# Routing of head 0: value gates of batch 0 stay in the prologue, the rest becomes steps inside head 0

### What is the reference?

```python
def _get_sel_gate(x, w, route_scale):            # sel_v: values, sel_o: outputs
    raw = jnp.einsum('bsd,ed->bse', x, w).reshape(B, S, H, E)      # B 2, S 1024, H 8, E 8
    vals, idx = jax.lax.top_k(jax.nn.sigmoid(raw), 2)
    vals = vals / jnp.clip(vals.sum(-1, keepdims=True), 1e-09) * route_scale
    return (jax.nn.one_hot(idx, E) * vals[..., None]).sum(-2)      # dense gate
gate_v = _get_sel_gate(x, sel_v_w, rs); gate_o = _get_sel_gate(x, sel_o_w, rs)
xv = jnp.einsum('bsd,hedp->bshep', x, v_w)
v = jnp.einsum('bshep,bshe->bhsp', xv, gate_v)
att = jax.nn.softmax(jnp.einsum('bhqp,bhkp->bhqk', q, k) * SCALE, axis=-1)
ctx = jnp.einsum('bhqk,bhkp->bqhp', att, v)
out = jnp.einsum('bshep,hepd->bsd', ctx[:, :, :, None, :] * gate_o[..., None], o_w)
```

### Which lines change?

The prologue finds only the value gates of batch 0, in tiles of 512 elements per partition where before a tile held 1024 (value and output sets of one batch together). Its steps on VectorE alternate with the last four low parts of yT. The value gates of batch 1, both output sets, the counts (four fp32 matmuls) and the slots are generators, of which head 0's stages take a step at fixed places: gate_chores in stage (0, 0) and slot_chores in stage (0, 1). GpSimd does the rank products of these sets, the sums of choices, the spread of batch 1's gates and the slot products ahead of its own work of head 0. The q and k weights of head 0 are split straight from SBUF, without the way through DRAM. Some buffers lie elsewhere.

```diff
-                load_qk(sp, 0)
...
+                        by_set = src.rearrange("p (t w m) -> p w t m", w=2, m=HE)
+                        odds_b = odds_v0 if g < GB else odds_v
+                        v_rows = slice(g % GB * GT * H, (g % GB + 1) * GT * H)
+                        o_rows = slice(g * GT * H, (g + 1) * GT * H)
+                        nc.scalar.activation(odds_b[:, v_rows, :].rearrange("p (t h) e -> p t (h e)", h=H),
+                                             by_set[:, 0], ACT.Exp, scale=-1.0).then_inc(log_out, 1)
+                        nc.scalar.activation(odds_o[:, o_rows, :].rearrange("p (t h) e -> p t (h e)", h=H),
+                                             by_set[:, 1], ACT.Exp, scale=-1.0).then_inc(a_out, 1)
...
+                act.wait_ge(a_out, count(("qk", 2 * DC - 1, 0)))
+                nc.scalar.activation(wqk_hi[:].rearrange("p w c n -> p (w c) n"), wqkT[:, :, 0:P],
+                                     ACT.Copy).then_inc(qk_hi_split, 1)
...
-                NGB = NGR // B
-                ranks = rank[:, :].unsqueeze(1).to_broadcast([P, NGB, E])
-                for n, b in enumerate((0, 0, 1, 1)):
-                    pool.wait_ge(hit_found, n + 1)
-                    ties = hit[:, b * NGB:(b + 1) * NGB, :]
-                    nc.gpsimd.tensor_tensor(ties, ties, ranks, ALU.mult).then_inc(hit_ranked, 1)
-                spread_gates(nc.gpsimd, pool, 0)
-                split_qk(pool, 0)
+                pool.wait_ge(qk_hi_split, 1)
+                nc.gpsimd.tensor_tensor(wqk_lo[:].rearrange("p w c n -> p (w c) n"), wqkT[:, :, 0:P],
+                                        f32(wqk_hi[:].rearrange("p w c n -> p (w c) n")),
+                                        ALU.subtract).then_inc(qk_split, 1)
...
-                pe.wait_ge(behind_ready, 1)
-                pe.wait_ge(chosen_done, 1)
-                for n, (weights, half) in enumerate(COUNTS):
-                    bank_free(len(units) + n)
-                    nc.tensor.matmul(count_bank(n), (all_ones, behind)[weights][:, :],
-                                     chosen[:, half * BANK:(half + 1) * BANK],
-                                     start=True, stop=True).then_inc(counted, 1)
...
+                def lowest(top, one):
+                    v.tensor_tensor(hit_v0[:], hit_v0[:], rank_b, ALU.mult).then_inc(gate_step, 1)
+                    yield
+                    settled()
...
+                def first_gates():
+                    p1, p2 = (t[:, :] for t in least_v0)
+                    dve.wait_ge(log_out, GB)
+                    v.tensor_scalar(odds_v0[:], odds_v0[:], 1.0, MAX_ODDS, ALU.add, ALU.min).then_inc(gate_step, 1)
+                    yield
...
+                    dve.wait_ge(spread, 2)
+                    v.tensor_tensor(gates_v[:, 0:TB].rearrange("p t h e -> p (t h) e"), first_v0[:], second_v0[:],
+                                    ALU.add).then_inc(spread, 1)
...
                 head = units.index(("log", GB - 1, 0))
                 for unit in units[:head]:
                     if unit[0] in SPLIT:
                         split(unit)
                 dve.wait_ge(rank_ready, E)
-                likeliest(0)
+                dve.wait_ge(route_in, 16)
+                gates = first_gates()
                 for unit in units[head:]:
                     if unit[0] in SPLIT:
+                        next(gates)
                         split(unit)
-                dve.wait_ge(route_in, 16)
-                lowest(0, first, 0)
-                next_likeliest(0)
-                likeliest(1)
-                lowest(0, second, 1)
-                lowest(1, first, 2)
-                next_likeliest(1)
-                shares(0)
-                lowest(1, second, 3)
-                shares(1)
-                spread_gates(v, dve, 1)
-                slots()
+                for _ in gates:
+                    pass
...
+                        pool.wait_ge(slots_ready, 1)
...
+                def route_rows():
+                    for n in range(len(RANKED) - 1):
+                        ranked(n)
+                    choose(0)
+                    scales(0)
+                    ranked(len(RANKED) - 1)
+                    choose(1)
...
+                    pool.wait_ge(region_ready, 1)
...
+                    for one, out in ((first_o, hit_o), (second_o, second_o)):
+                        for b in range(B):
+                            where = place.rearrange("p (h e t) -> p t h e", h=H, e=E)[:, b * TB:(b + 1) * TB]
+                            pick, mine = (t[:, b * NGB:(b + 1) * NGB, :].rearrange("p (t h) e -> p t h e", h=H)
+                                          for t in (out, one))
+                            nc.gpsimd.tensor_tensor(pick, mine, where, ALU.mult).then_inc(picked_out, 1)
...
+                def count_rows(weights):
+                    if weights == 0:
+                        pe.wait_ge(behind_ready, 1)
+                        pe.wait_ge(chosen_done, B)
+                    for half in range(2):
+                        if weights == 0:
+                            pe.wait_ge(turn_done, TURNS + half + 1)
+                        else:
+                            pe.wait_ge(place_read, half + 1)
+                        nc.tensor.matmul(count_bank(half), (all_ones, behind)[weights][:, :],
+                                         chosen[:, half * BANK:(half + 1) * BANK],
+                                         start=True, stop=True).then_inc(counted, 1)
...
+                        if (h, b) == (0, 1):
+                            count_rows(0)
                         if b == 0:
                             pe.wait_ge(v_split, h * PC + PC)
                         for kind, t in interleaved:
+                            if (h, b, kind, t) == (0, 1, "scores", 1):
+                                pe.wait_ge(place_step, 2)
                             {"values": values, "scores": scores}[kind](h, b, t)
+                            if (h, b, kind, t) == (0, 1, "values", 0):
+                                count_rows(1)
...
+                def open_set(key):
+                    o, h, one, least = gate_tiles(key, 0)
+                    if key == OPEN[0]:
+                        dve.wait_ge(rank_ready, E)
+                    v.tensor_scalar(o, o, 1.0, MAX_ODDS, ALU.add, ALU.min).then_inc(chore, 1)
+                    yield
+                    dve.wait_ge(chore, chores())
+                    v.tensor_reduce(least, o, AX.X, ALU.min).then_inc(chore, 1)
+                    yield
+                    dve.wait_ge(chore, chores())
+                    v.tensor_tensor(h, o, least.unsqueeze(2).to_broadcast(wide), ALU.is_equal).then_inc(hit_found, 1)
...
+                def gate_chores():
+                    v1, o0, o1 = OPEN
+                    yield from open_set(v1)
+                    yield from open_set(o0)
+                    yield from settle(v1, 0, 0)
+                    yield from settle(o0, 1, 0)
+                    yield from settle(v1, 2, 1)
+                    yield from open_set(o1)
+                    yield from settle(o0, 3, 1)
+                    dve.wait_ge(one_hot[o0], 1)
+                    yield from settle(o1, 4, 0)
+                    yield from share(*shares_of(0), 2, share_ready)
+                    yield from settle(o1, 5, 1)
...
+                def slot_chores():
+                    yield from share([t[:, :] for t in least_v], total_v[:, :], 4, share_v)
+                    yield from share(*shares_of(1), 6, share_ready)
+                    place_rows()
...
+                        v.tensor_tensor(place[:, cols], count_bank(half), place[:, cols], ALU.add).then_inc(place_step, 1)
+                    yield
...
+                def project(h, b, extra):
                     for i in range(QU):
                         w, g = 1 - i // GB, i % GB
                         cols = slice(g * BANK, (g + 1) * BANK)
+                        for _ in range(2 if b == 0 or i < 2 else 1):
+                            next(extra, None)
...
+                        extra = (gate_chores() if b == 0 else slot_chores()) if h == 0 else iter(())
+                        project(h, b, extra)
+                        next(extra, None)
                         for kind, t in interleaved:
+                            if (h, b, kind, t) == (0, 1, "values", 0):
+                                dve.wait_ge(spread_v, 3)
                             {"values": values, "scores": maxima}[kind](h, b, t)
+                            next(extra, None)
+                            if kind == "scores" and b == 1:
+                                next(extra, None)
...
+                            if u > ADDS:
+                                next(extra, None)
...
+                        for _ in extra:
+                            pass
+                        if (h, b) == (0, 0):
+                            output_gates(h, b)
```

(224 more changed lines are left out.)

186 lines of the change are left out of this document (88 added, 98 removed).

### Where does the old version spend its time?

The page is one execution under the profiler, slowest core; times in us unless marked ns, Lnnn a source line. Parts: engine busy times, 40 slices in busy tenths (PEclk is TensorE's granted clock), DMA queues, the critical chain, the costliest instruction groups (busy, mean ns, idle before and its releaser), DMA issues. The chain is left out here.

```text
span 1408.6 us, 19895 instructions
## 1 busy us (share of the span) xinstructions
PE 1306.7 (93%) x6922; PEld 1086.2 (77%) x6922; DVE 987.0 (70%) x2013; ACT 677.1 (48%) x1353; POOL 752.4 (53%) x631
## 2 busy tenths in 40 slices
PE   8149999999999999999999999999999898968898
PEld 7138888888888888888888888878888786756788
DVE  4867676767677777767676767686768575769852
ACT  4005463636464645454555545454546453435442
POOL 3400414323566667576757685767576888843300
PEclk9669999999999999999999999999999999987899
DMA  6133011322554456354726372637263965020000
GB/s 182 53 95 92 29 40 53 90 83 70 141 135 98 108 132 171 62 134 106 191 42 168 73 195 38 176 64 200 32 174 71 267 99 90 5 71 1 16 16 30
DMA packets 166373, 137.14 MB, mean 97 GB/s; under 512 B 12644, under 2 KB 161412, under 8 KB 166276
## 3 DMA queue, kind: packets, MB, share of 16 engines
q1 hardware_dynamic: 126852, 91.81, 21.3%
q0 software_dynamic: 39424, 44.07, 17.7%
HBM read 74.98 MB, written 60.82 MB: 96 GB/s over the span
## 5 line engine op out<-in xcount | busy, mean ns | idle before, releaser
L908 POOL DMA_INDIRECT acc<-out_sorted,slot x224 | 347.0, 1549 | 66.4 <-issue 64.4
L1354 DVE SCALAR_TENSOR_TENSOR part_v<-pair,gates_v,part_v 128x128 f32<-128x128 f32 x768 | 216.7, 343 | 137.6 <-ACT part_v L1198 137.6
L894 POOL DMA_INDIRECT ctx_sorted<-rows,slot x224 | 218.0, 973 | 151.9 <-DVE rows L1416 86.4
L1380 DVE TENSOR_TENSOR attnT_lo<-turn,attnT_hi 128x512 fp32r<-128x512 f32 x256 | 174.3, 688 | 61.8 <-ACT attnT_hi L1222 61.5
L1198 ACT ACTIVATE part_v<-pair,gates_v 128x128 f32<-128x128 f32 x256 | 81.8, 364 | 275.2 <-PE pair L988 275.2
L1222 ACT ACTIVATE attnT_hi<-turn 128x512 fp32r<-128x512 f32 x256 | 151.6, 599 | 79.3 <-PE turn L1032 76.9
L988 PE MATMUL pair<-wv_lo,yT_hi 128*128 128x512 f32 x512 | 162.3, 398 | 0.0
L988 PE MATMUL pair<-wv_hi,yT_hi 128*128 128x512 f32 x512 | 161.9, 397 | 0.0
L1032 PEld LDWEIGHTS turn<-ident,attn 128*128 128x128 f32 x1024 | 124.4, 140 | 47.7 <-DVE attnT_lo L1380 20.0
L988 PE MATMUL pair<-wv_hi,yT_lo 128*128 128x512 f32 x512 | 161.0, 395 | 0.0
L1032 PE MATMUL turn<-ident,attn 128*128 128x128 f32 x1024 | 152.3, 274 | 7.5 <-DVE attnT_lo L1380 6.6
(11 more groups left out here) (290 smaller groups left out, 2940.5 us busy)
## 6 DMA issues: line engine op xcount, KB each, us to landing
out_sorted<-attn SPq DMA_DIRECT2D x70, 512.0 KB
sorted_ctx<-ctx_sorted SPq DMA_DIRECT2D x70, 256.0 KB
raw<-in_L_ffn_v_w_dram SPq DMA_DIRECT2D x16, 512.0 KB, 5.5
raw<-in_L_ffn_o_w_dram SPq DMA_DIRECT2D x8, 1024.0 KB
ctx_sorted<-zeros SPq DMA_DIRECT2D x2, 2560.0 KB, 13.0
ctx_sorted<-rows,slot POOLq DMA_INDIRECT x224
acc<-out_sorted,slot POOLq DMA_INDIRECT x224, 3.9
acc<-in_x_dram SPq DMA_DIRECT2D x4, 512.0 KB, 5.9
```

The costliest lines, as they stand in the source:

```text
L894: nc.gpsimd.indirect_dma_start(out=ctx_sorted[h % 2], out_offset=bass.IndirectOffsetOnAxis(ap=slot[:, s, h, b * TB + t:b * TB + t + 1], ax ...
L908: nc.gpsimd.indirect_dma_start(out=acc[:, n, :], out_offset=None, in_=out_sorted[h % 2], in_offset=bass.IndirectOffsetOnAxis(ap=slot[:, s, ...
L1354: ins = nc.vector.scalar_tensor_tensor(out=part_v[:, n % RING, j, :], in0=value_banks(t)[:, e * P:(e + 1) * P], scalar=gates_v[:, n, h, e: ...
L1380: nc.vector.tensor_tensor(attnT_lo[:, u % PT, :], bank_of(turn, n), f32(attnT_hi[:, u % PT, :]), ALU.subtract).then_inc(turn_done, 1)
```

### How fast was the old version?

| What | Before |
|---|---|
| Time, median of 3 runs | 1410.91 us (1409.57 to 1411.92) |
| Profiled execution: its time, its span | 1410.4 us, 1408.6 us |
| TensorE busy | 1306.7 us, 93% |
| VectorE busy | 987.0 us, 70% |
| ScalarE busy | 677.1 us, 48% |
| GpSimd busy | 752.4 us, 53% |
| TensorE busy between 40 and 70 us | 0.00 us |
| VectorE busy in 40:50, 50:60, 60:70 | 9.79, 9.83, 9.65 us |

### Faster or slower?

Change in run time: -2.6%.

The changed kernel takes 1373.12 us (1371.85 to 1374.61, 6 runs) where the kernel before takes 1410.47 us beside it (6 runs): ratio 0.9738, 95% interval 0.9726 to 0.9750, 37.35 us less. The profiled execution took 1371.85 us with a span of 1369.8 us.

The account below looks back on a forecast made before the run. The prediction took VectorE to bound the prologue and TensorE the head stages. An earlier start of 49 us plus 2 of clock, less 19 given back, made 32 us less: 1379 us, 1367 to 1392 in 8 of 10 cases.

Parts of the forecast that it names:

- The prologue would be bound by VectorE: Prologue: VectorE sets its pace, ends near 44.5 us with most routing removed; head 0 starts near 45.5, 49 us earlier.
- 2 us back from half clock: Before head 0: TensorE idles for 6 us in place of 55, which may save 2 us at half clock.
- Stage (0, 0) would give back 11 us: Head 0's first stage: 33 steps, some 22 us on VectorE, exceed its slack where TensorE needs the work behind; 11 us lost.
- the prediction's 6.3 us a stage: Values and scores of a stage: two steps per tile pair exceed VectorE's slack by about 0.9 us for seven tiles.
- Stage (0, 1) would give back 8 us: Head 0's second stage: 14 us of VectorE, four fp32 count matmuls on TensorE and waits for GpSimd cost 8 us.
- The stores of the q and k weights would end at 43.5 us: End of the prologue: these stores end at 43.5 us, when the load that waited for them is issued.
- the 49 us of the earlier start: Prologue: with nearly all routing removed from TensorE's gap, head 0 starts near 45.5 us, 49 us earlier.
- The way to a slower kernel: Both head 0 stages: VectorE waits for GpSimd's products, TensorE behind it; each grows 30 us, 1420 us; chance of slower 0.03.

### Why was the prediction near, and which step of it was mis-sized?

The main cause of the gain: before, VectorE worked out all routing in the prologue, and TensorE was busy for 6.9 us between 39 and 95 us. Now the prologue ends after a quarter of the gates, and the rest runs in head stages in which TensorE sets the pace and VectorE had about a quarter of its time free. Head 0 starts 50.4 us sooner and its two stages grow by 10.7 us. With the 33 gate steps of head 0's first stage run in one piece ahead of it, and nothing else altered, the kernel took 1390.56 us, 17.4 more: TensorE waited once for 20.8 us. So that much of the 37.4 us is shown to hang on the placing in the first stage, and 5.2 more on the q and k weights (below). The steps of head 0's second stage had no run of their own: the stages' windows show 16.1 us more of VectorE there (58.84 after 42.75) in a stage that grew by 7.5. The prediction said 1379 us (1367 to 1392); measured were 1373.1 us.

- **The prologue would be bound by VectorE and end near 44.5 us, with head 0 at 45.5.** It ended at 44.08 and head 0's first matmul came at 44.40, after 94.83 before (at 45.08 to 45.77 in four further profiles with the same prologue). Right.
- **2 us back from half clock.** Not borne out. TensorE idles for 5.45 us and still starts at half clock: its matmuls of 512 columns take 0.63 us until 47.4 us and 0.39 after. Before they took 0.63 us from 94.8 to 98.8. In this profile the half-clock stretch is 0.9 us shorter, which is worth half of that. In the four further profiles it lasted 3.0, 4.3, 5.2 and 6.1 us, where before it lasted 4.0, so on the whole nothing came back.
- **Stage (0, 0) would give back 11 us, as two steps a tile exceed VectorE's slack by 0.9 us for seven tiles, and projection and turn units add 4 to 5.** This is the step that failed. The stage grew by 3.2 us, from 58.33 to 61.52 (up to 4.6 in other profiles of the same code). Two things were mis-sized. First, the excess of 0.9 us comes out if durations are added up, where the interval from start to start counts: seven tile pairs then hold 25.6 of 29 us (42 value products of 342 ns and 11.2 us of other work), which leaves 0.5 us a pair for two steps of 0.69. But six value products of 343 ns take 1.64 us and not 2.06, and a gate step of 0.69 us lets an independent one start after 0.61. VectorE was busy for 20.95 of 29 us among values and scores before and 28.80 of 29 after: the free 8 us held 14 steps. Over the whole stage the steps made VectorE busy for 17.6 us more, not 22. Second, a VectorE that fell behind by so little did not stop TensorE at each tile. The lag was paid once, with a wait of 1.22 us where the turn units begin. For projection and turn units together, priced at 4 to 5 us, 1.7 us of TensorE's 2.9 idle us are left, and 1.60 of these are the wait behind GpSimd told below.
- The price was then measured. 15 spare steps in each of the 14 stages of heads 1 to 7 cost 18.5 us in all, 1.3 us a stage, where the prediction's 6.3 us a stage would have given 88. Another 15 in each cost 125.5 us more, 0.60 us a step. So the slack of a stage's values and scores holds about 15 steps; other doses were not run. The change sits at its edge, with one step after each of 15 pieces of work.
- **Stage (0, 1) would give back 8 us.** Near. It grew by 7.5: 4.65 us of TensorE work, nearly all of it the four fp32 count matmuls (1.88 and 2.24 us) that before had run in the prologue, where TensorE had nothing else to do, and 2.84 us of waiting. Most of the waiting is one chain: VectorE's small gate_rows, the product of output shares and inverse row sums, took 1.97 us in place of 0.17 beside a GpSimd operation that had started 0.07 us earlier and took 2.00, the rows behind it were late, and TensorE waited 1.76 us. In the kernel with the gate steps ahead of the first stage, no GpSimd operation stood there; gate_rows took 0.17 us, that wait was gone, and stage (0, 1) took 64.24 us and not 66.68. That run also took VectorE's own steps away from there, so it does not separate the two, but the 1.80 us that gate_rows took longer are the size of the wait.
- The Trainium skill's page "SBUF — State Buffer", section "Who interferes with whom", says that a VectorE instruction with two SBUF inputs and a GpSimd instruction that reads SBUF exclude each other, and that the later one is blocked until the first ends. The trace agrees: the two end within 0.04 us of each other (109.10 and 109.14).
- **The stores of the q and k weights would end at 43.5 us, early enough for head 0 at 45.5.** Right only because the change also splits head 0's weights straight from SBUF. With the way through DRAM put back, VectorE was done at 44.85 us but head 0 began at 49.84, and the kernel took 1378.33 us, 5.2 more. The prediction had no term of its own for this; it lay within the 49 us of the earlier start.
- **The way to a slower kernel, TensorE waiting behind GpSimd at each step for 30 us a stage.** VectorE waited for GpSimd twice in the two stages, 1.28 us each time. TensorE had to wait behind one of them, for a rank product that stood in GpSimd's order behind a copy whose input came later. With the two swapped, TensorE's wait behind it fell from 1.60 to 0.23 us and the kernel took 1371.72 us, which is not resolved from 1373.12: about 1.05 us was lost again just behind, at half clock.

Predicted was 32 us less (51 won, 19 given back); measured 37.4. The term for stage (0, 0) alone, 11 in place of 3.2 to 4.6, is more than the difference; the clock term, which did not come, and the spread of the start between executions take some back. The forecast came out nearer than its worst term because these erred in the other direction.

### What carries over to other kernels?

Work of one engine that stands bare in front of a long stage can go into the idle time that the engine has there, one step after each piece of its work. Count the room as idle time in the windows and the price of a step as its interval from start to start. Here 15 steps a stage were nearly free and the next 15 cost their whole interval, so measure a dose and twice that dose before filling it.

When the longest path of a section is taken away, look at what was hidden beside it: here a store and load through DRAM that had cost nothing would have cost 5 us. And what ran on an idle engine (the fp32 counts) is paid in full where that engine is the one that sets the pace.

### What did the runs show that was not expected?

- A VectorE operation of 16 elements per partition took 1.97 us beside a GpSimd operation in place of 0.17 us. Whoever moves small operations into another stage should look at what GpSimd does in the same microseconds.
- A shorter wait did not keep the clock. At the seam of stages (0, 0) and (0, 1) TensorE waited 1.60 and 1.76 us in the changed kernel and kept its full clock; with GpSimd's two lines swapped it waited 0.23 and 1.75 us, and was granted 0.57 of it, close to its lower level of 1.2 GHz, in the 4 us after. The windows of the changed kernel and then of the swapped one behind the second wait:

```profile
110.50:115.00 4.50, 4.42 (x21) 3.68 (x22) 4.36 (x14) 1.20 (x2) 1.35 (x2) 1.00 0.00 2
```

```profile
111.00:115.00 4.00, 3.83 (x12) 3.10 (x13) 3.86 (x13) 0.60 (x1) 0.76 (x1) 0.57 0.01 2
```

  Three more profiles have the changed kernel's order there (those with 15 and with 30 spare steps in later stages, and the one with the weights by way of DRAM). TensorE waited 1.60 to 1.62 and 1.75 to 1.77 us in them, and the 4 us behind were granted 1.00 each time. Of the swapped order there is one profile, so whether the order or chance made the clock fall stays open: no run was made on it.
